# A graph layer on one core: the first stage is split anew between VectorE and ScalarE, two biases become one-row products, and loads of x go between stores of P

## The chip, the cores and the metric

The kernel runs on one core of one Trainium2 chip. The metric is the device time of one execution in microseconds (us); lower is better.

## The reference

One message-passing layer over N = 12500 nodes with D = 128 features and E = 200000 edges that are sorted by receiver:

```python
h = jnp.maximum(_layernorm(x, axis=-1), 0.0)
rel_inputs = jnp.concatenate([h[src], h[dst], edge_attr_128], axis=-1)
rel_effects = relu(rel_inputs @ re_w1 + re_b1) @ re_w2 + re_b2      # re_w1: 384 x 256, re_w2: 256 x 128
agg_effects = jax.ops.segment_sum(rel_effects, dst, num_segments=12500)
effect_inputs = jnp.concatenate([h, agg_effects], axis=-1)
x = x + relu(effect_inputs @ ea_w1 + ea_b1) @ ea_w2 + ea_b2         # ea_w1: 256 x 256, ea_w2: 256 x 128
```

All in float32. The biases are b1 (re_b1), b2 (re_b2), c1 (ea_b1) and c2 (ea_b2). Another encoder of the reference (oe_w1 and its like) is computed there and not used.

## The kernel before

The first layer of the edge network is taken apart: `P = h @ w1a + b1` is computed once for each node and stored to DRAM, so that an edge gathers the 1 KB row of its sender. `Q = h @ w1b` is made for a window of 128 nodes when a group of edges needs it, and the part of the edge's own features is multiplied by `w1c`, which is split into two parts (whi, wlo).

**First stage (nodes).** The nodes are cut into 98 tiles of 128 and 25 quads of four tiles (the last has empty tiles). x stays in SBUF as `x_all`, and SyncE loads it in six parts (`load_x`, line 320; the parts begin at quads 0, 2, 5, 10, 15 and 20). For each quad, in this order:

- VectorE takes the mean and variance of four tiles (`take_stats`, line 808; `aggregate`, line 818).
- ScalarE takes the root of the variances (`take_std`, line 634). VectorE inverts it (line 824) and computes the shift, minus mean times the inverse, for four tiles (`take_shift`, line 830).
- ScalarE normalises the four tiles with one Relu each (`normalise`, line 642), into `h_quad`.
- TensorE transposes the four tiles (line 1021) into PSUM. ScalarE copies them to `hT`, one of four buffers (line 659), and SyncE copies them within the chip to `hT_all` (`keep`, line 348).
- TensorE multiplies by w1a (line 1030; four products, each in two passes). VectorE adds b1, of which every partition holds a copy, in two halves (`take_P`, line 838) into `P_out`, one of four buffers, and SyncE stores the quad to `P_dram` (`store_P`, line 354).
- GpSimd adds c2 to x_all (`add_bias`, line 562), so that the last sum of the kernel adds x and c2 at once.

Between the quads VectorE also prepares the edge stage (`stage0`): the receivers of each group of 1792 edges minus the group's first (`count_locals`, lines 765 to 769), their largest and smallest (`take_range`, lines 773 and 774), a flag that tells whether every group fits in a window of 128 nodes (`find_faults`, line 780 on), and the same numbers in another order as bf16 (`turn_rows`, line 791). SyncE stores these two tables (`local`, `local_row`). The order of SyncE's queue is that of its code: loads of x, receivers, single receivers, the last rows of x, weights, and then `keep` and `store_P` alternately.

**Edge stage.** 112 groups of 14 tiles of 128 edges; two tiles are a pair, and there are 784 pairs. GpSimd gathers 128 rows of P with each instruction (`gather`, line 582), two groups ahead at most; it begins when all stores of P and of the locals have landed. For a pair TensorE transposes the edge features (line 1096) and multiplies (lines 1114 to 1118), VectorE adds the gathered rows (line 908), ScalarE and VectorE split the result into a high and a low part (lines 716 and 935), and TensorE sums over the edges of a receiver (lines 1145 and 1146). For each group TensorE makes Q (`make_Q`, line 1052). Fifteen groups behind, the node network runs for each tile (`node_slot`; its last product is at line 1084, its last sum at line 898), in slots between the pairs. After the last group the last tiles remain.

The code that waits for the receivers and makes Q, for one:

```python
def make_Q(g):
    pe.wait_ge(hTw_sem[g.k % 2], 16 * g.uses(2))
    nc.tensor.matmul(node_bank[1][:, 0:HID], hTw[:, g.k % 2, :], w1b[:, :], start=True, stop=True).then_inc(s.Qw_ps, 1)
```

## Time and profile before

| | |
|---|---|
| median of 3 runs | 2113.25 us (2107.11 to 2113.73) |
| the profiled execution, its own time | 2107.57 us |
| its span, first to last instruction | 2105.8 us |
| TensorE (PE) busy | 1892.4 us, 90% |
| VectorE (DVE) busy | 1760.3 us, 84% |
| ScalarE (ACT) busy | 1519.0 us, 72% |
| GpSimd (POOL) busy | 1521.3 us, 72% |
| DMA, mean over the span | 220 GB/s |

The page comes from one execution; a busy share is the share of the span in which the engine had an instruction running. Matmuls are pipelined, so that their durations overlap, and a busy TensorE is not one at its peak. A releaser behind "<-" is what ended the idle time of an engine in front of an instruction.

### The profile page before, as it was taken

To read this page: it belongs to the slowest core of one execution; us is meant where nothing else is said; L and a number is where in the kernel's file an instruction comes from. 1 tells how busy PE (TensorE), PEld (TensorE's weight loads), DVE (VectorE), ACT (ScalarE), POOL (GpSimd) and SP (SyncE) were. 2 spreads that over 40 slices of the span, in tenths; PEclk is the share of its full clock that TensorE was granted. 3 is DMA by queue.
4 is the path that set the end of the run, shared out by engine and by line. 5 is a ranking of instruction groups with operands and counts; after the bars stand their busy time and mean duration, and the time that the engine had idled before them with its cause. 6 is when DMAs were issued, how large, how long until landed. Compare 5 with 4: busy or idle time off the path is not lost.

```text
span 2105.8 us, 58711 instructions
## 1 busy us (share of the span) xinstructions
PE 1892.4 (90%) x14932; PEld 1814.6 (86%) x14932; DVE 1760.3 (84%) x3874; ACT 1519.0 (72%) x3792; POOL 1521.3 (72%) x1608
## 2 busy tenths in 40 slices
PE   4769888899999999999999999999999999999997
PEld 3568888888999998999999899899998988998996
DVE  6968888888888888888888888888888888888885
ACT  4647666677777777777777777777777777777774
POOL 2467777777777777777777777777777777777773
PEclk9989999999999999999999999999999999999998
DMA  7777677777777777777777777777777777777773
GB/s 231 271 247 218 208 211 217 211 214 221 224 221 222 221 223 221 222 221 223 222 222 221 221 225 221 223 220 225 219 224 223 220 222 218 226 222 223 225 226 94
DMA packets 257544, 462.79 MB, mean 220 GB/s; under 512 B 72772, under 2 KB 172652, under 8 KB 257500
## 3 DMA queue, kind: packets, MB, share of 16 engines
q1 hardware_dynamic: 181804, 256.34, 39.1%
q0 software_dynamic: 75264, 205.62, 33.9%
q10 hardware_dynamic: 432, 0.33, 0.1%
q8 instruction: 17, 0.28, 0.1%
q14 instruction: 27, 0.22, 0.0%
HBM read 397.39 MB, written 50.83 MB: 213 GB/s over the span
## 4 chain that ended last, share of the span: by engine, by line
PE 26%; POOL 26%; DMA 20%; issue 13%; DVE 10%; SPq 2%; ACT 1%; POOLq 1%; DVEq 0%; ACTq 0%
POOL area L582 26%; DMA area<-P_dram,idx 18%; PE bank L1114 3%; PE bank L1118 3%; PE bank L1115 3%; PE bank L1117 3%; PE bank L1116 3%; DVE bank L908 3%; DVE hlo L935 2%; PE bank L1145 2%; PE bank L1146 2%; PE bank L1096 2%; DMA e_in<-in_edge_attr 2%; DVE elo L919 2%; DVE oh L927 1%
## 5 line engine op out<-in xcount | busy, mean ns | idle before, releaser
L582 POOL DMA_INDIRECT area<-P_dram,idx x1568 | 1482.8, 946 | 486.5 <-issue 431.4
L716 ACT ACTIVATE hhi<-bank 128x512 fp32r<-128x512 f32 x784 | 473.2, 604 | 428.7 <-DVE bank L908 320.9
L908 DVE TENSOR_TENSOR bank<-bank,area 128x512 f32<-128x512 f32 x784 | 544.2, 694 | 172.8 <-DMA area<-P_dram,idx 153.5
L935 DVE SCALAR_TENSOR_TENSOR hlo<-bank,hhi 128x512 fp32r<-128x512 f32 x784 | 538.0, 686 | 6.0 <-ACT hhi L716 0.3
L1114 PE MATMUL bank<-whi,ehi 128*128 128x256 f32 x1568 | 507.6, 324 | 31.6 <-DVE hlo L935 31.1
L1145 PE MATMUL bank<-hhi,oh 128*128 128x258 f32 x1568 | 475.6, 324 | 0.0
L1118 PE MATMUL bank<-Qlo,ohT 128*128 128x256 f32 x1568 | 444.6, 284 | 0.0
L1117 PE MATMUL bank<-Qhi,ohT 128*128 128x256 f32 x1568 | 444.6, 284 | 0.0
L1115 PE MATMUL bank<-wlo,ehi 128*128 128x256 f32 x1568 | 444.3, 283 | 0.0
L1116 PE MATMUL bank<-whi,elo 128*128 128x256 f32 x1568 | 443.6, 283 | 0.0
L919 DVE TENSOR_TENSOR elo<-bank,ehi 128x256 fp32r<-128x256 f32 x784 | 329.8, 421 | 105.1 <-ACT ehi L710 94.3
L1146 PE MATMUL bank<-hlo,oh 128*128 128x258 f32 x1568 | 413.8, 284 | 0.0
L1096 PE MATMUL bank<-ident,e_in 128*128 128x128 f32 x1568 | 305.3, 277 | 117.4 <-DVE oh L927 103.1
L680 ACT ACTIVATE dist<-row,minus_part 128x256 f32<-128x256 bf16 x784 | 392.3, 500 | 17.1 <-DMA row<-local_row_dram 17.1
L720 ACT ACTIVATE ohT<-dist,one_col 128x256 fp32r<-128x256 f32 x784 | 394.5, 503 | 0.0
L1114 PEld LDWEIGHTS bank<-whi,ehi 128*128 128x128 f32 x1568 | 298.7, 190 | 60.6 <-issue 57.2
L927 DVE TENSOR_TENSOR oh<-bank,col 128x256 fp32r<-128x256 f32 x784 | 325.8, 416 | 0.0
L1096 PEld LDWEIGHTS bank<-ident,e_in 128*128 128x128 f32 x1568 | 190.3, 141 | 139.5 <-DVE elo L919 116.2
L1145 PEld LDWEIGHTS bank<-hhi,oh 128*128 128x128 f32 x1568 | 302.1, 193 | 2.9
L1146 PEld LDWEIGHTS bank<-hlo,oh 128*128 128x128 f32 x1568 | 301.1, 192 | 2.9
L710 ACT CAST ehi<-bank 128x256 fp32r<-128x256 f32 x784 | 291.3, 372 | 14.6 <-PE bank L1118 6.7
L1115 PEld LDWEIGHTS bank<-wlo,ehi 128*128 128x128 f32 x1568 | 301.1, 192 | 0.0
(74 smaller groups left out, 2267.7 us busy)
## 6 DMA issues: line engine op xcount, KB each, us to landing
e_in<-in_edge_attr SPq DMA_DIRECT2D x112, 896.0 KB
row<-local_row_dram SPq DMA_DIRECT2D x112, 448.0 KB, 5.2
area<-P_dram,idx POOLq DMA_INDIRECT x1568
sums_dram<-zeros SPq DMA_DIRECT2D x116, 129.0 KB
win<-sums_dram SPq DMA_DIRECT2D x112, 129.0 KB
sums_dram<-win_out SPq DMA_DIRECT2D x112, 129.0 KB
P_dram<-area SPq DMA_DIRECT2D x25, 512.0 KB, 3.4
S_in<-sums_dram SPq DMA_DIRECT2D x98, 129.0 KB
```

The source lines that it names most:

```text
L582: nc.gpsimd.indirect_dma_start(out=P_in[:, b, t, :], out_offset=None, in_=P_dram[:, :], in_offset=bass.IndirectOffsetOnAxis(ap=idx[:, g.k ...
L716: nc.scalar.activation(hhi[:, v.k % 2, :, 0:HID], pre[v.k % 2], ACT.Relu).then_inc(s.hi_ok, 1)
L908: nc.vector.tensor_tensor(pre[b], pre[b], P_in[:, g.k % 2, 2 * at:2 * at + 2, :], ALU.add).then_inc(s.pre_ok, 1)
L935: nc.vector.scalar_tensor_tensor(hlo[:, b, :, 0:HID], pre[b], 0.0, hhi[:, b, :, 0:HID].bitcast(f32), ALU.max, ALU.subtract).then_inc(s.lo_ ...
L1096: mm = nc.tensor.transpose(eT_bank[u.k % 2][:, t * L:(t + 1) * L], e_in[:, g.k % 2, 2 * at + t, :], ident[:, :])
L1114: nc.tensor.matmul(o, ehi[:, b, of_tile], whi[:, :], start=True, stop=False)
L1115: nc.tensor.matmul(o, ehi[:, b, of_tile], wlo[:, :], start=False, stop=False)
L1116: nc.tensor.matmul(o, elo[:, b, of_tile], whi[:, :], start=False, stop=False)
L1117: nc.tensor.matmul(o, ohT[:, b, t, :], Qhi[:, g.k % 2, :], start=False, stop=False)
L1118: mm = nc.tensor.matmul(o, ohT[:, b, t, :], Qlo[:, g.k % 2, :], start=False, stop=True)
L1145: nc.tensor.matmul(o, oh[:, b, t, :], hhi[:, b, t, :], start=(at == 0 and t == 0), stop=False)
L1146: mm = nc.tensor.matmul(o, oh[:, b, t, :], hlo[:, b, t, :], start=False, stop=(at == PAIRS - 1 and t == 1))
```

## The change

In the first stage VectorE normalises with one instruction for each tile, (x - mean) * inverse, and the Relu moves into ScalarE's copy out of PSUM, which now writes `hT_all` itself; `hT`, `keep` and the shift are gone. ScalarE also moves P out of PSUM, without b1. b1 and c2 are held in one partition and are added by one-row products (ones x bias) in `make_Q` and at the end of the node network; GpSimd's `add_bias` is gone. The loops of the first stage are written out. SyncE loads x for quads 0 to 9 ahead of the receivers, which come in 96, 15 and 1 rows, and the other three parts of x ahead of the stores of P of quads 0, 3 and 8. One reduction over |local - 63.5|, taken by ScalarE, replaces the two. `turn_rows` comes in two halves; the iota, wlo and the flag are done within the stage.

```diff
-        hT = of_stage1[...]
-        hT_bank, P_bank = [bank[0], bank[3]], [bank[1:3], bank[4:6]]
+        hT_bank, P_bank = bank[6:8], [bank[2:4], bank[4:6]]
...
# SyncE
-                load_x(0)
-                sp.dma_start(recv[0:NG - 1, :], dst[0:(NG - 1) * GE].rearrange("(g e) -> g e", e=GE)).then_inc(s.dst_in, 16)
+                for c in range(3):
+                    load_x(c)
+                sp.dma_start(recv[0:96, :], dst[0:96 * GE].rearrange("(g e) -> g e", e=GE)).then_inc(s.dst_in, 16)
+                sp.dma_start(recv[96:NG - 1, :], dst[96 * GE:(NG - 1) * GE].rearrange("(g e) -> g e", e=GE)).then_inc(s.dst_in, 16)
                 sp.dma_start(recv[NG - 1:NG, :], dst[TAIL0:E].rearrange("(g e) -> g e", e=GE)).then_inc(s.dst_in, 16)
-                for c in range(1, NXC):
-                    load_x(c)
...
-                run(sp, NQ + 1, node_step, 4, [rounded(2, 10, 4), rounded(11, NQ, 4)])
+                for q in range(NQ):
+                    if q in (0, 3, 8):
+                        load_x(3 + (0, 3, 8).index(q))
+                    if q == 8:
+                        load_x_rest()
+                    if q == 11:
+                        store_locals()
+                    store_P(Step(q))
...
# GpSimd
-                    nc.gpsimd.tensor_tensor(x_all[:, q.span(QUAD), :], x_all[:, q.span(QUAD), :],
-                                            c2_all[:, :].unsqueeze(1).to_broadcast([L, QUAD, D]), ALU.add).then_inc(s.x_biased, 1)
...
# ScalarE
-                    for t in range(QUAD):
-                        h = nc.scalar.activation(h_quad[...], x_all[...],
-                                                 ACT.Relu, bias=shift[:, q.k % 2, t:t + 1], scale=rstd[:, q.k % 2, t:t + 1])
+                def keep_hT(q):
+                    act.wait_ge(s.hT_ps, q + 1)
+                    nc.scalar.activation(hT_all[:, q * QUAD * L:(q + 1) * QUAD * L], hT_bank[q % 2][:, :], ACT.Relu).then_inc(s.hT_ok, 1)
+
+                def take_P(q):
+                    for half in range(2):
+                        act.wait_ge(s.P_ps, 2 * q + half + 1)
+                        if half == 0 and q >= 4:
+                            act.wait_ge(P_st[q % 4], 16 * (q // 4))
+                        nc.scalar.copy(P_out[:, q % 4, 2 * half:2 * half + 2, :],
+                                       P_bank[q % 2][half][:, :].rearrange("p (t c) -> p t c", t=2)).then_inc(s.P_ok, 1)
+
+                for q in range(3):
+                    take_std(q)
+                for q in range(NQ):
+                    keep_hT(q)
+                    if q >= 1:
+                        take_P(q - 1)
+                    if q + 3 < NQ:
+                        take_std(q + 3)
+                    if q == 4:
+                        act.wait_ge(s.local_ok, 1)
+                        nc.scalar.activation(spread[0:NG, :], local[0:NG, :], ACT.Abs, bias=middle[0:NG, 0:1]).then_inc(s.spread_ok, 1)
...
# VectorE
+                def normalise(q):
+                    dve.wait_ge(s.rstd_ok, q + 1)
+                    dve.wait_ge(s.agg_ok, QUAD * (q + 1))
+                    if q >= 2:
+                        dve.wait_ge(s.hT_ps, q - 1)
+                    for t in range(QUAD):
+                        n = q * QUAD + t
+                        h = nc.vector.tensor_scalar(h_quad[:, q % 2, t, :], x_all[:, n, :], mv[:, n, 0:1], rstd[:, n:n + 1],
+                                                    ALU.subtract, ALU.mult)
+                    h.then_inc(s.h_ok, 1)
+
+                stage0 = {2: place_iota, 3: count_locals, 5: take_most, 6: find_faults,
+                          8: lambda: turn_rows(0), 10: lambda: turn_rows(1), 13: split_w1c, 20: take_flag}
+                for q in range(NQ):
+                    invert_std(q)
+                    normalise(q)
+                    if q + 3 < NQ:
+                        take_stats(q + 3)
+                        aggregate(q + 3)
+                    if q in stage0:
+                        stage0[q]()
...
# TensorE
-                    nc.tensor.matmul(node_bank[1][:, 0:HID], hTw[:, g.k % 2, :], w1b[:, :], start=True, stop=True).then_inc(s.Qw_ps, 1)
+                    nc.tensor.matmul(node_bank[1][:, 0:HID], hTw[:, g.k % 2, :], w1b[:, :], start=True, stop=False)
+                    nc.tensor.matmul(node_bank[1][:, 0:HID], ones[0:1, :], b1_row[:, :], start=False, stop=True).then_inc(s.Qw_ps, 1)
...
                         for k in range(2):
-                            mm = nc.tensor.matmul(node_bank[0][:, 0:D], U[:, k, :], u2[:, k, :], start=(k == 0), stop=(k == 1))
-                        mm.then_inc(s.o_ps, 1)
+                            nc.tensor.matmul(node_bank[0][:, 0:D], U[:, k, :], u2[:, k, :], start=(k == 0), stop=False)
+                        nc.tensor.matmul(node_bank[0][:, 0:D], ones[0:1, :], c2_row[:, :], start=False, stop=True).then_inc(s.o_ps, 1)
```

How instructions move on SyncE's queue, from its beginning to the first stores. In the names, `area` is the memory of the first stage (the receivers, P_out). Before:

```order
L320 DMA x_all<-in_x 128x8x128
L323 DMA area<-in_dst 111x1792
L324 DMA area<-in_dst 1x1792
L320 DMA x_all<-in_x 128x12x128
L320 DMA x_all<-in_x 128x20x128 x3
L320 DMA x_all<-in_x 128x17x128
L328 DMA begins<-in_dst 1x111x1
```

Now, the whole first stage of the same queue (seven loads of weights and two of lists, which stand between the first two pieces, are left out):

```order
L319 DMA x_all<-in_x 128x8x128
L319 DMA x_all<-in_x 128x12x128
L319 DMA x_all<-in_x 128x20x128
L323 DMA area<-in_dst 96x1792
L324 DMA area<-in_dst 15x1792
```

```order
L319 DMA x_all<-in_x 128x20x128
L346 DMA P_dram<-area 128x4x256 x3
L319 DMA x_all<-in_x 128x20x128
L346 DMA P_dram<-area 128x4x256 x5
L319 DMA x_all<-in_x 128x17x128
L332 DMA x_all<-in_x 84x128
L346 DMA P_dram<-area 128x4x256 x3
L351 DMA local_dram<-area 112x1792
L353 DMA local_row_dram<-area 112x1792
L346 DMA P_dram<-area 128x4x256 x14
```

Half of the parts of x now stand behind the receivers, the weights and stores of P, and no copy of hT is left between the stores.

VectorE, one quad in the steady part. Before:

```order
L824 RECIPROCAL area<-area 128x4
L838 TENSOR_TENSOR area<-bank,b_all 128x512
L830 SCALAR_TENSOR_TENSOR area<-area 128x4
L808 BN_STATS area<-x_all 128x6 x4
L838 TENSOR_TENSOR area<-bank,b_all 128x512
L818 BN_AGGR area<-area 128x2 x4
```

Now, quads 4 and 5 with what follows them:

```order
L800 RECIPROCAL area<-area 128x4
L809 TENSOR_SCALAR e_in<-x_all,area 128x128 x4
L790 BN_STATS area<-x_all 128x6 x4
L796 BN_AGGR area<-area 128x2 x4
L800 RECIPROCAL area<-area 128x4
L809 TENSOR_SCALAR e_in<-x_all,area 128x128 x4
L790 BN_STATS area<-x_all 128x6 x4
L796 BN_AGGR area<-area 128x2 x4
L747 TENSOR_REDUCE area<-area 112x1
```

The two sums with b1 and the shift have left the engine, and the four normalisations (into h_quad, which lies in `e_in`) have come in.

## Rows read from the trace of the kernel before

**Rows 1.** The page: its head, and the gather's group of part 5.

```profile
span 2105.8 us, 58711 instructions
...
L582 POOL DMA_INDIRECT area<-P_dram,idx x1568 | 1482.8, 946 | 486.5 <-issue 431.4
```

**Rows 2.** Timeline of POOL: first and last gather (start us, us, what, idle before).

```profile
115.39 1.10 POOL L582 DMA_INDIRECT area<-P_dram,idx  x1 [9.05 <-DMA P_dram<-area]
...
2074.70 0.95 POOL L582 DMA_INDIRECT area<-P_dram,idx  x1 [0.30 <-issue]
```

**Rows 3.** The gather's line: its engine's idle time (us, times), then who waited for it.

```profile
  DVE bank L908: 46.0, 151
...
  DVE bank L908: 153.5, 102
```

**Rows 4.** Stretches of the first stage: us, busy (instructions) by engine, PEclk, DMA share, GB/s.

```profile
8.50:18.00 9.50, 1.08 (x4) 0.71 (x4) 1.51 (x10) 1.91 (x6) 1.26 (x1) 1.00 0.50 118
...
24.00:32.00 8.00, 6.71 (x24) 5.29 (x24) 7.79 (x19) 3.63 (x10) 3.26 (x2) 1.00 1.03 292
...
56.00:100.00 44.00, 35.26 (x159) 26.78 (x159) 42.44 (x165) 31.55 (x82) 16.67 (x14) 0.92 0.74 262
```

**Rows 5.** The same view, 700 us of the edge stage (40 groups); PE comes first.

```profile
300.00:1000.00 700.00, 645.59 (x5178) 624.67 (x5177) 596.23 (x1266) 517.76 (x1291) 529.37 (x561) 0.99 0.73 219
```

**Rows 6.** Timeline of VectorE, one quad of the first stage.

```profile
91.64 0.87 DVE L808 BATCH_NORM_STATS2 area<-x_all 128x6 f32<-128x128 f32 x4
...
93.95 0.87 DVE L830 SCALAR_TENSOR_TENSOR area<-area 128x4 f32<-128x4 f32 x1
94.92 0.87 DVE L808 BATCH_NORM_STATS2 area<-x_all 128x6 f32<-128x128 f32 x4
```

**Rows 7.** Timeline of ScalarE and TensorE, one quad of the first stage.

```profile
48.09 0.59 ACT L659 COPY e_in<-bank 128x512 f32<-128x512 f32 x1
48.19 0.60 PE L1021 MATMUL bank<-ident,e_in 128*128 128x128 f32 x4
...
48.57 0.30 ACT L634 ACTIVATE area<-area,eps_col 128x4 f32<-128x4 f32 x1
...
48.81 1.99 PE L1030 MATMUL bank<-w1a,e_in 128*128 128x256 f32 x8
```

**Rows 8.** Timeline of VectorE and of SyncE's queue, the first loads.

```profile
5.61 0.87 DVE L808 BATCH_NORM_STATS2 area<-x_all 128x6 f32<-128x128 f32 x4 [4.62 <-DMA x_all<-in_x]
...
21.40 0.88 DVE L808 BATCH_NORM_STATS2 area<-x_all 128x6 f32<-128x128 f32 x4 [11.21 <-DMA x_all<-in_x]
...
30.97 3.73 SPq L328 DMA_DIRECT2D begins<-in_dst  x1
...
40.62 0.60 SPq L348 DMA_DIRECT2D hT_all<-e_in  x1
```

**Rows 9.** Timeline of VectorE: the last sum of P with b1.

```profile
109.30 0.69 DVE L838 TENSOR_TENSOR area<-bank,b_all 128x512 f32<-128x512 f32 x1 [0.17 <-PE bank L1030]
```

**Rows 10.** DMA issues of the first 116 us: KB each, median us to landing.

```profile
P_dram<-area SPq DMA_DIRECT2D x25, 512.0 KB, 3.4
```

**Rows 11.** Groups of VectorE by line, first 116 us: busy us, mean ns of one | idle.

```profile
L818 DVE BATCH_NORM_AGGREGATE area<-area 128x2 f32<-128x6 f32 x100 | 9.3, 156 | 0.2
L791 DVE CAST area<-area 112x1792 bf16<-112x1792 f32 x1 | 4.1, 4144 | 0.0
L824 DVE RECIPROCAL area<-area 128x4 f32<-128x4 f32 x25 | 4.1, 162 | 1.7 <-ACT area L634 1.7
...
L773 DVE TENSOR_REDUCE area<-area 112x1 f32<-112x1792 f32 x1 | 2.0, 1986 | 0.0
...
L767 DVE TENSOR_SCALAR area<-area 112x1792 f32<-112x1792 int32 x1 | 1.2, 1154 | 0.0
```

**Rows 12.** TensorE's product for Q by its line (ns min/median/max), and from the chain's end.

```profile
L1052 PE MATMUL bank<-w1b,hTw x224: 377/380/764, 119.0 to 2052.1; 128*128 128x256 f32 x112
...
2102.25 1.24 PE bank L1084 x4
```

More of the change, by code:

```diff
@@ L144, in bass_gnn_preln_layer_kernel @@
         most = early(1)
-        least = early(1)
         outside = early(4)
@@ new lines, in transpose_h, with make_P @@
+                def transpose_h(q):
+                    pe.wait_ge(s.h_ok, q + 1)
+                    if q >= 2:
+                        pe.wait_ge(s.hT_ok, q - 1)
+                    for t in range(QUAD):
+                        mm = nc.tensor.transpose(hT_bank[q % 2][:, t * L:(t + 1) * L], h_quad[:, q % 2, t, :], ident[:, :])
+                    mm.then_inc(s.hT_ps, 1)
+                def make_P(q):
+                    pe.wait_ge(s.hT_ok, q + 1)
+                    for half in range(2):
+                        if q >= 2:
+                            pe.wait_ge(s.P_ok, 2 * (q - 2) + half + 1)
+                        for t in range(2):
+                            n = q * QUAD + 2 * half + t
+                            mm = nc.tensor.matmul(P_bank[q % 2][half][:, t * HID:(t + 1) * HID],
+                                                  hT_all[:, n * L:(n + 1) * L], w1a[:, :], start=True, stop=True)
+                        mm.then_inc(s.P_ps, 1)
@@ L1036, in node_step @@
+                for q in range(NQ):
+                    transpose_h(q)
+                    if q >= 1:
+                        make_P(q - 1)
+                    if q == 16:
                         pe.wait_ge(s.faults_ok, 1)
[L1037 to L1039 removed]
+                        nc.tensor.matmul(flag_bank, ones[:, :], faults[:, :], start=True, stop=True).then_inc(s.flag_ps, 1)
```

271 lines of the change are left out of this document (86 added, 185 removed).

## The prediction

> **What bounds the kernel now.** I read the page first, for the span, the shares and the costliest groups; then the timeline of GpSimd's queue, for where its work begins and ends; then who waits for it; then the first 116 us by line and by stretch.
>
> The largest group outside TensorE is the row gather of the edge stage: 1568 instructions, 946 ns each, with 431.4 us of "issue" between them [rows 1]. The first starts at 115.39 us and the last at 2074.70 [rows 2]. That is 1959.3 us for 1567 steps, 1.250 us a gather, 17.5 us for a group of 14. All waits of that queue for the adds that free its buffers sum to 46.0 us in 151 waits, 0.30 each, which is the gap that stands between any two gathers anyway; the adds, in turn, waited 153.5 us for gathers [rows 3]. So the gathers run freely from first to last, and the compute follows. The span has three parts: 115.4 us until the first gather, 1959.3 us of gathers, and 31.1 us after the start of the last one. Only what moves the first gather, or slows the compute below the gathers' pace, or lengthens the tail, can change the time.
>
> The first gather waited for the last stores of P [rows 2]. The last sum for them on VectorE ended at 109.99 [rows 9], so 5.4 us lie between the end of the last eviction and the first gather. In that first stage VectorE repeats every 3.28 us (94.92 less 91.64), 0.87 of it in a 4-element operation [rows 6]. Earlier it stood idle for 11.21 us, until the second load of x had landed [rows 8].
>
> **The change part by part.** A step is one quad (512 nodes); there are 25.
>
> *VectorE.* Out go two sums of P with b1 (0.69 us [rows 9]), the shift (the 0.87 above) and one of two reductions; in come four normalisations of 128 elements. The nearest row from above is a statistics instruction, four of which take 0.87 [rows 6]; from below it is the wide tensor_scalar, 1154 ns for 1792 elements, which is 0.64 ns an element [rows 11], so 0.08 us for 128 and nothing fixed. Four cost 0.33 to 0.87; I take 0.7, nearer the upper one, since its size is the same. With reciprocal 0.16, statistics 0.87, aggregation 0.37 [rows 6, 11] and 0.1 of hand-over (my guess) the step is 2.2 us.
>
> *ScalarE.* A step becomes three moves of 128x512 at 0.59 and one root at 0.30 [rows 7]: 2.1 us, instead of four normalisations, a move and a root.
>
> *TensorE.* Unchanged: transposes start at 48.19, products at 48.81 and last 1.99 [rows 7]. With the next transposes starting as the last product drains, that is 2.4 us a step. So the three engines need 2.2, 2.1 and 2.4 us, and TensorE becomes the slowest in the stage.
>
> *Insertions on VectorE.* The wide tensor_scalar 1.2, one reduction 2.0, the cast of rows 4.1 in two halves [rows 11]. The reduction now also waits for ScalarE's wide Abs, which I price at the 0.64 to 1.0 ns an element of the neighbouring rows, 1.1 to 1.8 us, and which stands in front of that engine's next move of rows. Together some 9 us, of which VectorE's own slack of 0.2 a step hides about half: 4 to 5 us.
>
> *The loads.* x for quads 0 to 9 now goes first: 2.62 MB. In the stretch from 24 to 32 us the queue moved x alone at 292 GB/s with a share of 1.03, so 284 at full share [rows 4]: 9.2 us, done at about 12. VectorE's 11.2 us of waiting shrink to 1 or 2; its first normalisation starts near 11.5 and the first P leaves ScalarE near 16.5. The receivers, 0.8 MB, follow as 96, 15 and 1 rows. Today they go as 111 rows, and in their stretch, 8.5 to 18 us, the DMA engines are half busy at 118 GB/s [rows 4]. The Trainium skill ("DMA: Bandwidth & Descriptors", section "Why a DMA increments its semaphore by 16 and not by 1") says that a load runs on the largest number of engines up to 16 that divides its rows: 3 for 111, 16 for 96; the trace's half-busy stretch agrees. I take 2.3 us for them at full rate; were they as slow as today, everything behind them would come 8 us later.
>
> *The queue behind.* After the receivers SyncE issues the 111 single receivers (3.73 us) and then weights and lists (34.70 to 40.62, 5.9 us) [rows 8]. So the load of quads 10 to 14 starts near 14.1 + 3.7 + 5.9 = 23.7 us, and the first store of P behind it. Copying hT within the chip (25 x 256 KB) is gone from this queue, as ScalarE writes hT_all itself. In the stretch with only stores and copies the queue moved 262 GB/s at a share of 0.74, 353 at full share [rows 4]; a P store of 512 KB [rows 10] is then 1.5 us and lands 1.9 later. From 23.7 the queue must move x for quads 10 to 24 (3.8 MB, 13.3 us), P for quads 0 to 10 (16.3 us) and the two tables of locals (1.2 MB, 3.4 us): 56.7. P of quad 11 then lands at 60.1 and frees the buffer that quad 15 needs. Ten more quads, 15 to 24, the first at 60.8, the others at TensorE's 2.4: 82.4. The engines alone would be there at 16.5 + 24 x 2.4 + 4 = 78. I take 82.4, since queue and engines both have to be obeyed. The first gather starts 5.4 later, at 87.8, which is **27.6 us earlier**.
>
> *The one-row passes.* Each group gets a b1 product of 256 columns, two passes; each node tile a c2 product of 128 columns, two passes. The row of the same shape is 380 ns [rows 12]. The Trainium skill ("TensorE: Matmul & The Clock Gate", section "Why this matters for your kernels") says that a product over 32 rows takes as long as one over 128. If that carries to one row, the passes cost full price; a price by rows would be nearly nothing. My sum takes the full price from our rows: at most 2 x 0.38 + 2 x 0.31 x 98/112 = 1.3 us a group by durations, and about half of it by spacing, since products overlap. TensorE is idle 54.4 of 700 us over 40 groups [rows 5], 1.36 us a group by the same overlapping account. So they fit beside the gathers: nothing. If that cover were gone they would cost 112 x 0.65 to 1.3 = 73 to 146 us. In the tail nothing covers them: the last two tiles run one after the other, four passes in 1.24 us [rows 12], so two more are 0.6 a tile by duration; I take 0.5, **1.0 us for two**.
>
> *Nothing:* the small loads of b1 and c2 (behind the first x), the earlier iota, wlo and flag work on VectorE (in its slack behind TensorE; without it, they are part of the 4 to 5 us), and GpSimd's sums over x, which were done before the last P.
>
> **Sum.** 2107.57 (the profiled execution) - 27.6 + 1.0 = 2081.0. That execution is 5.7 below the median of the three runs (2113.25) and at the low end of their spread of 6.6 us; for a median of new runs I add 2: **2083 us**.
>
> **Rivals.**
> - *The engines, not the queue, set the stage's end* (78 or less), if x and P share the queue better than I think. First gather at 77 to 83: 2071 to 2077. For it: 3.4 us of my path are locals that needn't all lie there.
> - *The stage ends late*, first gather at 95 to 105: the normalisation costs 0.29 each, the reduction waits for Abs, P's buffers run out after every load of x. VectorE alone would then need 2.6 a step; 2089 to 2098. For it: the order on SyncE lets a store of P wait behind 1.3 MB of x three times.
> - *The one-row passes end the cover of the edge stage.* TensorE's step also contains the wait of ScalarE for Qhi, which now comes one product later. It decides from 17.5 us of compute a group; today's is 16.2 at most. With half the price uncovered, 112 x 0.33 = 37 us more: 2120, **slower**; with all of it, 2154. Against it: gathers never wait, and the adds wait for gathers 102 times [rows 3].
> - *No change*: the store of the last quad isn't what releases the gathers, but the lists or locals are, or a later start is made up by slower gathers. Against it: the wait of 9.05 us names P [rows 2].
>
> **How the numbers follow.** Forecast (first gather at 83 to 95): 0.68. Engines alone: 0.11. Late stage: 0.13. Passes uncovered: 0.05. No change: 0.03. The range goes from 2072 to 2098, from the early rival's values to the late one's, with the 6 us by which runs of one kernel differ. 0.3% is 6.3 us, about what a measurement can tell from no change: faster 0.92, same 0.04, slower 0.04.
>
> **What would show it.** First gather near 88 us; 1.25 us between gathers, waits on the adds still 0.3; no wait of VectorE over 2 us before 20 us, and a GB/s row without the hole at 8.5 to 18; four normalisations in about 0.7; steps of 2.4 in the second half of the stage; ScalarE waiting for P_dram stores at quads 4 to 15 and hardly later; TensorE's idle share in the edge stage down by about half a us a group. Wrong would be: a last P ready before 76 or after 90, a gather queue that waits for adds by whole us, or a tail over 33 us.

## The result and the profile after

The changed kernel takes 2084.45 us, the median of four runs (2080.93 to 2084.86). The kernel before, measured beside it, takes 2111.66 (2107.11 to 2113.73, four runs). The ratio is 0.987, 95% interval 0.985 to 0.9891: 1.3% or 27 us faster. The profiled execution took 2080.93 us, its span is 2079.2.

The head of the page and the group of the gathers, which answer [rows 1]:

```profile
span 2079.2 us, 58978 instructions
PE 1998.7 (96%) x15352; PEld 1851.6 (89%) x15352; DVE 1750.1 (84%) x3898; ACT 1523.9 (73%) x3743; POOL 1485.4 (71%) x1584
...
L562 POOL DMA_INDIRECT area<-P_dram,idx x1568 | 1482.7, 946 | 536.2 <-issue 461.6
```

The timeline of GpSimd around its first and its last gathers, which answers [rows 2] (columns: start, duration, engine, line, operation, tile, count, idle time before and its releaser):

```profile
86.79 1.10 POOL L562 DMA_INDIRECT area<-P_dram,idx  x1 [58.77 <-DMA P_dram<-area]
...
2046.03 0.95 POOL L562 DMA_INDIRECT area<-P_dram,idx  x1 [0.30 <-issue]
```

The kernel falls into the same three parts. The first gather starts at 86.79 instead of 115.39, 28.6 us earlier. From first to last gather it is 1959.24 us, as before (1959.3). What follows the start of the last gather is 33.1 us (2079.2 less 2046.03) instead of 31.1. So 2107.57 - 28.6 + 2.0 = 2081.0, and the profiled execution says 2080.93. The whole gain lies in the first stage, and of what lies behind it only the tail takes 2 us back.

The timeline of VectorE in that stage, at its start and in its middle (x4: four instructions under one row). It answers [rows 6] and [rows 8]:

```profile
5.61 0.87 DVE L790 BATCH_NORM_STATS2 area<-x_all 128x6 f32<-128x128 f32 x4 [4.61 <-DMA x_all<-in_x]
...
8.33 0.87 DVE L790 BATCH_NORM_STATS2 area<-x_all 128x6 f32<-128x128 f32 x4 [0.26 <-DMA x_all<-in_x]
...
9.72 1.12 DVE L809 TENSOR_SCALAR e_in<-x_all,area 128x128 f32<-128x128 f32 x4
...
27.13 2.02 DVE L747 TENSOR_REDUCE area<-area 112x1 f32<-112x1792 f32 x1 [1.37 <-ACT area L636]
...
65.29 1.11 DVE L809 TENSOR_SCALAR e_in<-x_all,area 128x128 f32<-128x128 f32 x4
66.32 0.86 DVE L790 BATCH_NORM_STATS2 area<-x_all 128x6 f32<-128x128 f32 x4
67.22 0.38 DVE L796 BATCH_NORM_AGGREGATE area<-area 128x2 f32<-128x6 f32 x4
67.51 0.14 DVE L800 RECIPROCAL area<-area 128x4 f32<-128x4 f32 x1
67.69 1.11 DVE L809 TENSOR_SCALAR e_in<-x_all,area 128x128 f32<-128x128 f32 x4
```

Three things are to be seen. The wait for the second load of x, 11.21 us before the change, is 0.26 now. A step is 67.69 less 65.29, which is 2.40 us, instead of 3.28; neighbouring steps have 2.41. And in the middle rows no idle time stands in brackets: VectorE works without a gap, so it is the engine that sets the pace. Four normalisations take 1.03 us from start to start of the next kind (65.29 to 66.32), more than any other part of the step.

SyncE's queue, its first issues (the duration is that of the issue, not of the transfer):

```profile
0.80 3.81 SPq L319 DMA_DIRECT2D x_all<-in_x  x3
...
9.88 0.85 SPq L327 DMA_DIRECT2D begins<-in_dst  x1
...
16.73 0.79 SPq L319 DMA_DIRECT2D x_all<-in_x  x1
```

The load of quads 10 to 14 (the last row) is issued at 16.73, not at 23.7. The issue of the single receivers starts at 9.88 and takes 0.85 us instead of 3.73 [rows 8]. It does not wait for the transfers ahead of it: from 0 to 9.88 us the DMA engines moved 225 GB/s, which is 2.2 MB, and the loads ahead of it are 2.62 MB of x and 0.8 MB of receivers.

Three stretches by engine (busy us of PE, PEld, DVE, ACT, POOL, then granted clock, DMA share, GB/s) answer [rows 4] and [rows 5]:

```profile
8.50:18.00 9.50, 5.79 (x19) 4.59 (x20) 9.22 (x53) 2.66 (x8) 0.00 (x0) 1.00 1.07 244
...
56.00:85.00 29.00, 25.97 (x134) 20.73 (x132) 19.59 (x106) 20.60 (x42) 0.00 (x0) 1.00 0.73 253
300.00:1000.00 700.00, 685.76 (x5363) 640.53 (x5362) 600.15 (x1269) 525.39 (x1299) 529.37 (x561) 1.00 0.73 221
```

The hole in the transfers is filled: 244 GB/s in place of 118. In the edge stage TensorE's idle time over 700 us has fallen from 54.4 to 14.2 us, yet the gathers have kept their pace.

ScalarE's list of waits in the stage (us in total, times, longest us) holds no store of P:

```profile
ACT area L623 <- PE bank L974: 15.1, 45, 1.1
ACT hT_all L616 <- PE bank L964: 9.0, 6, 2.4
ACT L611 <- DVE area L796: 7.0, 1, 7.0
ACT area L611 <- DVE area L796: 0.9, 1, 0.9
```

The last move of P ends at 82.80, and the first gather starts 4.0 us later.

### The profile page after: what moved, and what is told of

It reads as the page before. It is cut to its first block, busy times and chain, and to the rows that moved or that the text cites. A ratio compares the mean times of both kernels' runs of the same rounds, so it can differ in the third digit from the quotient of the medians.

```text
span 2079.2 us, 58978 instructions
## 1 busy us (share of the span) xinstructions
PE 1998.7 (96%) x15352; PEld 1851.6 (89%) x15352; DVE 1750.1 (84%) x3898; ACT 1523.9 (73%) x3743; POOL 1485.4 (71%) x1584
## 4 chain that ended last, share of the span: by engine, by line
POOL 37%; PE 30%; issue 14%; DMA 9%; DVE 7%; POOLq 1%; ACT 1%; SPq 0%; DVEq 0%; ACTq 0%
POOL area L562 37%; DMA area<-P_dram,idx 8%; PE bank L1062 3%; PE bank L1093 3%; PE bank L1063 3%; PE bank L1066 3%; PE bank L1064 3%; PE bank L1065 3%; PE bank L1094 3%; PE bank L1044 2%; DVE bank L856 2%; DVE hlo L883 1%; DVE e_in L809 1%; PE bank L1032 1%; PE bank L1000 1%
## 5 line engine op out<-in xcount | busy, mean ns | idle before, releaser
L1093 PE MATMUL bank<-hhi,oh 128*128 128x258 f32 x1568 | 463.7, 317 | 0.0
L1065 PE MATMUL bank<-Qhi,ohT 128*128 128x256 f32 x1568 | 439.4, 280 | 0.0
L655 ACT ACTIVATE dist<-row,minus_part 128x256 f32<-128x256 bf16 x784 | 390.4, 498 | 12.7 <-DMA row<-local_row_dram 12.7
L1044 PE MATMUL bank<-ident,e_in 128*128 128x128 f32 x1568 | 301.1, 274 | 22.3 <-DVE oh L875 15.6
L1064 PEld LDWEIGHTS bank<-whi,elo 128*128 128x128 f32 x1568 | 299.2, 191 | 0.0
```

Source lines behind the costliest of these rows:

```text
L1064: nc.tensor.matmul(o, elo[:, b, of_tile], whi[:, :], start=False, stop=False)
L1065: nc.tensor.matmul(o, ohT[:, b, t, :], Qhi[:, g.k % 2, :], start=False, stop=False)
L1093: nc.tensor.matmul(o, oh[:, b, t, :], hhi[:, b, t, :], start=(at == 0 and t == 0), stop=False)
```

## The experiments

Twelve kernels ran (there is no e6), in four groups, each with the kernel before beside it. That kernel had medians of 2108.91 (with e1 to e4), 2110.21 (e5 to e9), 2113.46 (e10 to e12) and 2109.15 us (e13). These differ by up to 4.6 us, so a row is compared with the row of after by its distance from the kernel before of its own group, and not by its median alone: after is 27.2 us below, e1 4.1, e2 15.5, e3 25.7, e4 21.6, e5 31.2, e8 29.7, e10 28.9, e11 31.0 and e13 32.8. "First gather", "gathers" and "tail" are the three parts of the span in the one profiled execution of each kernel, in us.

| kernel | median us (range, runs) | ratio, 95% interval | first gather | gathers | tail |
|---|---|---|---|---|---|
| after | 2084.45 (2080.93 to 2084.86, 4) | 0.987 (0.985 to 0.9891) | 86.79 | 1959.24 | 33.1 |
| e1: old kernel, new order of loads | 2104.77 (2102.9 to 2109.65, 10) | 0.9978 (0.9969 to 0.9988) | 112.24 | 1963.29 | 32.36 |
| e2: new kernel, old order | 2093.37 (2092.17 to 2099.26, 4) | 0.9923 (0.9906 to 0.994) | 99.53 | 1963.68 | 34.29 |
| e3: all of x ahead | 2083.2 (2082.74 to 2083.42, 4) | 0.9877 (0.986 to 0.9893) | 88.88 | 1959.52 | 32.90 |
| e4: receivers as 111 rows | 2087.29 (2086.7 to 2087.79, 4) | 0.9897 (0.988 to 0.9913) | 93.24 | 1959.05 | 32.87 |
| e5: no b1, no c2 | 2079.03 (2077.54 to 2079.56, 4) | 0.9852 (0.9836 to 0.9869) | 86.89 | 1959.23 | 29.59 |
| e7: four more one-row products | 2350.04 (2 runs) | 1.1136 (1.1113 to 1.1158) | 86.70 | 2199.75 | 61.35 |
| e8: biases in full tiles | 2080.51 (2079.57 to 2081.09, 4) | 0.9859 (0.9843 to 0.9876) | 86.86 | 1959.21 | 31.73 |
| e9: P moved by VectorE | 2106.18 (1 run) | none, one run | 110.64 | 1960.42 | 33.36 |
| e10: GpSimd adds c2 | 2084.56 (2079.69 to 2085.78, 4) | 0.9866 (0.985 to 0.9883) | 88.20 | 1959.06 | 30.68 |
| e11: GpSimd normalises one tile in four | 2082.43 (2081.79 to 2082.78, 4) | 0.9853 (0.9837 to 0.987) | 83.31 | 1964.06 | 33.64 |
| e12: e7's products with full rows | 2161.47 (2 runs) | 1.0228 (1.0208 to 1.0249) | 87.40 | 2013.37 | 59.04 |
| e13: e8 and e11 together | 2076.36 (2074.18 to 2078.26, 5) | 0.9846 (0.9832 to 0.9859) | 82.55 | 1959.44 | 31.85 |

### e1 and e2: the order of loads alone, and all but the order

e1 puts the new order of SyncE's loads into the old kernel, e2 the old order into the new one:

```diff
-                load_x(0)
-                sp.dma_start(recv[0:NG - 1, :], dst[0:(NG - 1) * GE].rearrange("(g e) -> g e", e=GE)).then_inc(s.dst_in, 16)
+                for c in range(3):
+                    load_x(c)
+                sp.dma_start(recv[0:96, :], dst[0:96 * GE].rearrange("(g e) -> g e", e=GE)).then_inc(s.dst_in, 16)
+                sp.dma_start(recv[96:NG - 1, :], dst[96 * GE:(NG - 1) * GE].rearrange("(g e) -> g e", e=GE)).then_inc(s.dst_in, 16)
```

> The kernel before with the new order of the first loads alone: x for quads 0 to 9 ahead of the receivers, which come as 96, 15 and 1 rows; the rest of x right behind them. If the first wait of VectorE (11.2 us for the second load of x) is a part of the gain by itself, the first gather comes at 104 to 107 instead of 115.4, and the time falls by 8 to 11 us. Rival: SyncE's queue, which issues loads until 40 us and only then copies hT and stores P, sets the stage; then the four buffers fill and the first gather comes at 111 to 115, 0 to 4 us less.

> The changed kernel with the old order of loads: x for quads 0 and 1, receivers as 111 and 1 rows, all other x, single receivers, weights, then stores of P alone. The work on the engines is the new one. If the order gives 9 to 11 us of the 27, the first gather comes at 96 to 98 instead of 86.8 and the time is 9 to 11 us over the changed kernel. Rival: the engines catch up, since P is stored without x in between, and it is 0 to 4 us.

The new order brings the old kernel's first gather only 3.2 us forward (115.39 to 112.24), as the rival in e1's expectation had it (111 to 115). Its reason, full buffers, is not seen: VectorE waits for no store of P in e1. In the new kernel it is worth 12.7 (99.53 to 86.79), or 11.7 by the distances from before; the 9 to 11 expected for e2 were too few. VectorE's waits in the first 40 us of e1 say where the rest went:

```profile
DVE area L767 <- DMA area<-in_dst: 7.1, 1, 7.1
DVE area L810 <- DMA x_all<-in_x: 5.7, 2, 4.7
```

Before, VectorE waited 15.8 us for x. Now it waits 5.7 for x and 7.1 for the receivers, 3.0 less in all. The old code asks for the receivers early in the stage; in the new code they are asked for behind quad 3, when they have landed. So the order needed its partner, a later place for the work on the receivers. (No kernel moves that place alone; that the wait moved is what the rows show.) With the old order the wait is all there, in e2's timeline of VectorE:

```profile
21.06 0.87 DVE L788 BATCH_NORM_STATS2 area<-x_all 128x6 f32<-128x128 f32 x4 [12.82 <-DMA x_all<-in_x]
```

### e3: all of x ahead of the stores of P

```diff
+                for c in range(3, NXC):
+                    load_x(c)
...
-                    if q in (0, 3, 8):
-                        load_x(3 + (0, 3, 8).index(q))
```

> The changed kernel with all of x loaded right behind the receivers and no load between the stores of P. The prediction's term was a queue that is full from the load of quads 10 to 14 on, with stores of P behind loads of x; by it nothing changes in total (the same bytes), the first gather stays within 2 us of 86.8, but ScalarE waits for stores at other quads. Theory from the trace: the queue has slack and VectorE sets the stage with 2.41 us a quad; then it is within 2 us too, provided that the first stores, which now wait behind 3.8 MB of x until about 30 us, free their buffers before quad 4 needs them at 27 us; they don't quite, so 1 to 4 us later. Rival: the weights and stores come so late that it costs 8 us or more.

First gather at 88.88, 2.1 us later; by the distances from before e3 is 1.5 us slower than after, less than the intervals can tell. The wait that my forecast had put into the changed kernel does exist here, in ScalarE's waits:

```profile
ACT area L623 <- DMA P_dram<-area: 7.5, 1, 7.5
```

A store of P that lies behind the rest of x holds up ScalarE for 7.5 us, once; 2.1 us reach the end of the stage. Loading x between the stores removes the wait.

### e4: the receivers as 111 rows again

```diff
-                sp.dma_start(recv[0:96, :], dst[0:96 * GE].rearrange("(g e) -> g e", e=GE)).then_inc(s.dst_in, 16)
-                sp.dma_start(recv[96:NG - 1, :], dst[96 * GE:(NG - 1) * GE].rearrange("(g e) -> g e", e=GE)).then_inc(s.dst_in, 16)
+                sp.dma_start(recv[0:NG - 1, :], dst[0:(NG - 1) * GE].rearrange("(g e) -> g e", e=GE)).then_inc(s.dst_in, 16)
```

> The changed kernel with the receivers as 111 and 1 rows, behind x for quads 0 to 9 as in the change. If 111 rows run on 3 of the 16 DMA engines, this load takes 10 to 12 us instead of some 4, what stands behind it comes 6 to 8 us later, the locals wait on VectorE for 1 to 4 us at quad 3, and the first gather comes 1 to 6 us later. If the number of rows doesn't matter, nothing changes (within 1 us).

The first gather comes at 93.24, 6.4 us later. Stretches of e4 by engine, to be read against after's 1.07 and 244 GB/s, and 1.09 and 286:

```profile
8.50:18.00 9.50, 5.86 (x19) 4.66 (x20) 9.22 (x53) 2.67 (x8) 0.00 (x0) 1.00 0.57 174
18.00:24.00 6.00, 4.26 (x23) 3.45 (x21) 1.69 (x12) 4.29 (x10) 0.00 (x0) 1.00 0.51 140
```

and its VectorE, which in after had no such wait:

```profile
23.81 0.15 DVE L738 CAST area<-area 112x1 f32<-112x1 int32 x1 [4.24 <-DMA area<-in_dst]
```

Half-busy engines until the receivers are in are what a load on a few engines looks like. Here the trace agrees with the rule of the Trainium skill ("DMA: Bandwidth & Descriptors", section "Why a DMA increments its semaphore by 16 and not by 1") that the prediction drew on; the price is 6.4 us of the first gather and 5.6 of the distance from before, near the 8 that the prediction named and just above the 1 to 6 expected for e4.

### e5: without the one-row products

The products for b1 in the edge stage and for c2 are left out; the kernel computes without these two biases.

```diff
-                    nc.tensor.matmul(node_bank[1][:, 0:HID], ones[0:1, :], b1_row[:, :], start=False, stop=True).then_inc(s.Qw_ps, 1)
...
-                        nc.tensor.matmul(node_bank[0][:, 0:D], ones[0:1, :], c2_row[:, :], start=False, stop=True).then_inc(s.o_ps, 1)
```

> The changed kernel without the one-row passes, so that b1 and c2 are left out of the result. The profile of the change has TensorE busy 96% instead of 90%, and VectorE's waits for gathers down from 153.5 to 60.0 us. If the passes alone did that and the gathers still cover them, TensorE goes back to about 90% and the waits to 130 to 160 us, the gathers still take 1959 to 1964 us, and the time falls only by the tail, 33.1 to about 31.3: 1.5 to 2 us under the changed kernel. Rival: the passes cost something in the edge stage too, and the time falls by over 5 us.

The gathers do not change (1959.23 against 1959.24), so the edge stage covers all of their cost; only the tail becomes shorter, by 3.5 us where at most 2 were expected. The passes themselves are 1.5 of it (see the tail in the section on the prediction). From 300 to 1000 us:

```profile
300.00:1000.00 700.00, 644.20 (x5204) 624.23 (x5203) 595.22 (x1268) 518.88 (x1297) 529.36 (x561) 0.99 0.73 221
```

TensorE's busy time is 41.6 us lower than after (685.76), for 40 groups, 1.04 us a group.

### e7 and e12: four more products a group, of one row and of 128

What does a one-row product cost once the cover is used up? e7 adds four products of zeros, with one row each, to every group, as shown. e12 has `ones[:, :], zeros[:, 0:HID]` in their place, 128 rows, and gives b1 and c2 full tiles as well, zero but for their first row.

```diff
+                    for _ in range(4):
+                        nc.tensor.matmul(node_bank[1][:, 0:HID], ones[0:1, :], zeros[0:1, 0:HID], start=False, stop=False)
```

> The changed kernel with four more one-row products of 256 columns with zeros in each group (eight more passes), the same result. Priced at the 0.31 us to the next matmul that the change's trace has for such a pass, this is 2.5 us a group. By spacing TensorE is taken 14.9 of the 17.5 us of a group in the change, so it would come to 17.4 and just fit: 0 to 30 us more. If the account by durations were right (no slack beyond 0.1 to 0.4 us), the edge stage would be bound by TensorE and the time rise by 112 x 2.1 to 2.4, 240 to 270 us.

> The four more zero products a group of e7, now with 128 rows of ones and zeros instead of one; b1 and c2 too lie in the first row of a full tile, the other rows zero. Theory: e7's 266 us came of TensorE's clock, which fell to half behind each burst of one-row passes; full rows keep the clock, and TensorE, at 96% before, gets 392 groups x 4 more products at some 0.12 us or less in spacing: TensorE's time grows by 190 us at most over a span where it had some 80 to 140 us of idle time, the granted clock stays above 0.97 and the time comes to 2084 to 2200, well under e7's 2350. Rival: e7's time was the products' own, the clock a by-product: the time stays within 30 us of 2350.

e7 takes 266 us more than after, e12 77 us. Both make the edge stage wait for TensorE: GpSimd waits 304.8 us in 275 waits for the adds in e7 and 134.3 in 289 in e12. But most of e7's price is not that of four products. Its TensorE around one burst:

```profile
1007.21 1.99 PE L1001 MATMUL bank<-zeros,ones 1*128 1x256 f32 x8
1009.04 0.65 PE L1002 MATMUL bank<-b_row,ones 1*128 1x256 f32 x2
1009.62 0.58 PE L1095 MATMUL bank<-hhi,oh 128*128 128x258 f32 x1
1010.00 0.42 PE L1096 MATMUL bank<-hlo,oh 128*128 128x258 f32 x1
1010.22 0.42 PE L1095 MATMUL bank<-hhi,oh 128*128 128x258 f32 x1
```

and e12's:

```profile
1002.82 1.89 PE L1005 MATMUL bank<-zeros,ones 128*128 128x256 f32 x8
1004.54 0.59 PE L1006 MATMUL bank<-b_row,ones 128*128 128x256 f32 x2
1004.79 0.47 PE L1099 MATMUL bank<-hhi,oh 128*128 128x258 f32 x1
1005.10 0.28 PE L1100 MATMUL bank<-hlo,oh 128*128 128x258 f32 x1
```

Among themselves the products cost nearly the same: eight passes in 1.99 and in 1.89 us. Behind them two things differ. The first product of the ordinary kind starts 0.58 us after L1002 with one row, and 0.25 us after L1006 with full rows. And then e7's ordinary products last 0.42 us and start 0.21 us apart, where e12's last 0.28: e7's stretches show the granted clock.

```profile
1007.20:1009.60 2.40, 2.40 (x11) 1.77 (x10) 0.28 (x1) 0.03 (x1) 1.79 (x3) 0.97 0.97 360
1009.60:1012.60 3.00, 3.00 (x15) 2.98 (x15) 1.85 (x5) 2.04 (x5) 1.67 (x2) 0.50 0.95 329
300.00:1000.00 700.00, 698.74 (x5006) 656.72 (x5005) 534.63 (x1121) 465.51 (x1147) 484.01 (x513) 0.93 0.65 198
```

Behind a burst of ten one-row passes the clock is granted at 0.50, 1.2 GHz, although TensorE is busy without a gap. Over the stretch of 700 us it is 0.93. The mean over e7's whole span is 0.924 and over e12's 0.992. As an estimate, the clock then takes 0.076 x 2347.8 = 178 us from e7 and 0.008 x 2159.8 = 17 from e12, 161 more. The later start of the next product is 0.33 x 112 = 37, and the products themselves 0.10 x 112 = 11. These sum to 209, beside the 189 that lie between e7 and e12, so that the clock is by far the largest term and the exact shares stay open.

So e7's first expectation (0 to 30 us more) missed. Its time lies in the 240 to 270 us of the other account, that by durations, but not for that account's reason, as e12 has the same number of products. The theory on record for e12 held: the single rows and the clock behind them, and not the number of products, make most of it. In the changed kernel itself, with one b1 product a group, the clock stays at 1.00 from 1009.6 to 1012.6 us as well as over the 700 us. Why the clock falls behind one-row passes is not settled.

### e8: b1 and c2 in full tiles

As in after, but b1_row and c2_row have 128 rows, zero but for the first, and the products read all of `ones`.

> The changed kernel with b1 and c2 in row 0 of tiles of 128 rows that are otherwise zero, and 128-row products with the full tile of ones: the same columns and passes, the same result. In the change a one-row pass of 128 columns is followed by the next matmul after 0.207 us, a full one after 0.111; in the tail at the lower clock two take 0.74 us and four full ones 1.22. If a single row is what makes a pass dearer, the full ones need 0.11 and 0.22 us, TensorE's busy share falls from 96% towards 92%, and the tail is 0.2 to 0.6 us shorter; the time is the same within 1 us. If it is something else (the change of weights, the last pass of a sum), nothing of it changes.

```profile
300.00:1000.00 700.00, 665.39 (x5383) 642.62 (x5381) 600.32 (x1273) 520.62 (x1303) 529.37 (x561) 1.00 0.73 221
```

The same work with 128 times the rows takes 20.4 us less of TensorE in these 700 us (685.76 for one row) and 1.4 us less in the tail, where 0.2 to 0.6 were expected. TensorE's busy share falls from 96% to 93%. Of the 41.6 us that the one-row passes cost there, half was due to their shape. By the distances from before e8 is 2.5 us faster than after, within what the intervals leave open. The groups of TensorE by line, first after, then e8 (busy us, mean ns of one):

```profile
L1000 PE MATMUL bank<-b_row,ones 1*128 1x256 f32 x224 | 78.3, 429 | 0.0
```

```profile
L1003 PE MATMUL bank<-b_row,ones 128*128 128x256 f32 x224 | 67.1, 381 | 0.0
```

### e9: VectorE moves P, as before

```diff
-                        nc.scalar.copy(P_out[:, q % 4, 2 * half:2 * half + 2, :],
+                        nc.vector.tensor_copy(P_out[:, q % 4, 2 * half:2 * half + 2, :],
```

> The changed kernel with P moved out of PSUM by VectorE (a plain copy in halves, without b1), as in the kernel before, and not by ScalarE. VectorE's step of 2.41 us gets two copies of 0.6 to 0.7 more: 3.6 to 3.8 a quad. If VectorE sets the stage, the first gather comes at 110 to 118 instead of 86.8 and the time rises by 24 to 31 us, so that nearly all the gain is gone; if the queue (as the prediction had it) or TensorE set it, the rise is under 20 us.

VectorE's timeline:

```profile
81.31 1.12 DVE L799 TENSOR_SCALAR e_in<-x_all,area 128x128 f32<-128x128 f32 x4
...
83.54 1.25 DVE L808 COPY area<-bank 128x512 f32<-128x512 f32 x2
...
84.91 1.11 DVE L799 TENSOR_SCALAR e_in<-x_all,area 128x128 f32<-128x128 f32 x4
```

The step grows to 3.60 us, by the whole 1.2, and the first gather comes 23.9 us later. Were a queue or another engine the bound, with slack for VectorE, part of the 1.2 would have been hidden in each step. The last normalisation starts at 100.64 instead of 75.04, 25.6 us later, and the last P is out of PSUM at 106.64 instead of 82.80, 23.8 later. The difference of 1.8 lies at the end of the stage: in after TensorE is then further behind VectorE, with 7.8 us from the last normalisation to the last P against 6.0 in e9. This is one run without a ratio, so it is the parts of its profile that count.

### e10 and e11: work for GpSimd

e10 lets GpSimd add c2 to x_all again, behind each quad's normalisation, without the c2 product. e11 lets it normalise the fourth tile of each quad:

```diff
+                    nc.gpsimd.tensor_scalar(h_quad[:, q % 2, QUAD - 1, :], x_all[:, n, :], mv[:, n, 0:1], rstd[:, n:n + 1],
+                                            ALU.subtract, ALU.mult).then_inc(s.hp_ok, 1)
...
-                    for t in range(QUAD):
+                    for t in range(QUAD - 1):
```

> GpSimd adds c2 to x_all again, quad by quad behind VectorE's shift as in the kernel before, and the one-row c2 passes are gone; all the rest is as after. It asks whether taking these 15 additions off GpSimd was needed. Theory: two one-core streams of VectorE, the shift and the reduction, are slowed only while both inputs of an instruction come from SBUF together with GpSimd's, and the normalisation, with one input, isn't: VectorE's step of 2.41 us a quad stays under 2.55, the first gather 0 to 3 us later than the 86.8 of after, the tail about 1 us shorter for the missing passes, the time 2082 to 2087. Rival: the collision costs what the shift showed in the kernel before (3.28 against 2.41 us a quad), 0.5 to 0.9 us in each of 15 quads: first gather 94 to 100, the time 2091 to 2098.

> GpSimd normalises the fourth tile of each quad, VectorE the other three. Theory: VectorE's 2.41 us a quad sets the stage, so its step falls by one tile's 0.26 to about 2.15 us, close under TensorE's 2.17: first gather 83 to 85 (2 to 4 us earlier), the time 2079 to 2083. Rival: GpSimd's tile takes longer than VectorE's three together, or slows VectorE through their common port, so that the step stays at 2.4 or grows: first gather 87 to 92, the time 2084 to 2090.

In e10 VectorE's step stays at 2.41 us (its normalisations start at 64.07, 66.48 and 68.89) with GpSimd's sums of 1.27 us, which run beside its statistics: they cost it nothing. The first gather is 1.4 us later and the tail 2.5 shorter. Of the 1.4, 0.8 is there by quad 2, whose statistics start at 9.1 instead of 8.3; the likely cause, not tested, is the added load of c2 into 128 partitions. The distance from before is 28.9 us against 27.2, within the intervals: in the new kernel the sums on GpSimd neither win nor lose.

In the kernel before they did lose time. Its shift reads two operands from SBUF, and so does GpSimd's sum. Here are two shifts of the kernel before and the GpSimd instructions around them:

```profile
36.05 0.15 DVE L830 SCALAR_TENSOR_TENSOR area<-area 128x4 f32<-128x4 f32 x1
...
57.64 0.94 DVE L830 SCALAR_TENSOR_TENSOR area<-area 128x4 f32<-128x4 f32 x1
```

```profile
34.71 1.27 POOL L562 TENSOR_TENSOR x_all<-x_all,c_all 128x512 f32<-128x512 f32 x1 [4.68 <-ACT e_in L642]
37.97 1.27 POOL L562 TENSOR_TENSOR x_all<-x_all,c_all 128x512 f32<-128x512 f32 x1 [1.99 <-ACT e_in L642]
...
57.29 1.27 POOL L562 TENSOR_TENSOR x_all<-x_all,c_all 128x512 f32 x1 [2.08 <-ACT e_in L642]
```

The shift that starts while a sum runs lasts until 58.58, just behind the end of the sum at 58.56 (57.29 + 1.27); the one that starts between two sums takes 0.15 us. It is so throughout: 17 shifts that start within a sum take 0.57 to 0.95 us and end 0.02 behind it, and the eight others 0.15 to 0.17. All 25 take 15.1 us, of which some 11 are this wait. So the 0.87 us of the shift in [rows 6] were not its own work, and of the 0.87 that each step of 3.28 lost in the change (3.28 to 2.41), about 0.7 is a wait that would also have gone with the sums alone. That is an estimate: no kernel leaves the sums out and keeps the shift.

In e11 the first gather is at 83.31, 3.5 us earlier. VectorE's step fell to 2.2; GpSimd needs 0.87 for its tile. VectorE's three tiles take 0.83 us (62.47 to 63.30), where three of after's four would take 0.77, so GpSimd's tile beside them costs a little. By the distances from before e11 is 3.8 us faster than after, still less than the intervals can tell; the profiled execution lost what it had won by slower gathers (1964.06 us, see the last section).

### e13: e8 and e11 together

> The two edits that helped, together: GpSimd normalises the fourth tile of each quad (e11), b1 and c2 lie in the first row of full tiles (e8). Theory: they act in different places and add up: first gather 83 to 84 as in e11, gathers 1959.2 us, or 1964 where they start 1.254 us apart, tail 31 to 32.5 as in e8, so the time is 2076 to 2082, 2 to 5 us under after's 2084.45, and the ratio to before 0.983 to 0.986. Rival: the gathers' rate sets everything after the edge stage and falls with an earlier start, so that the time stays at 2083 to 2086, as e11's profile (gathers 1964 us) could suggest.

The timeline of VectorE:

```profile
61.70 1.00 DVE L826 TENSOR_SCALAR e_in<-x_all,area 128x128 f32<-128x128 f32 x3
...
63.91 1.01 DVE L826 TENSOR_SCALAR e_in<-x_all,area 128x128 f32<-128x128 f32 x3
```

The step is 2.21 us. The first gather is 4.2 us earlier than in after, a little more than expected (82.55 for 83 to 84), and the tail 1.3 shorter, 5.5 together; the two profiled executions differ by 5.3 (2075.6 against 2080.93) and the distances from before by 5.6. The ratios to before are 0.9846 and 0.987 with intervals that overlap, so that the gain over after rests on the parts of the span more than on the ratios. It is the lowest ratio of all kernels tried, and clearly below the kernel before.

## Why the prediction was right, and where it was not

The time was 2084.45 for 2083 forecast, inside the range, and faster as forecast. The division into three parts was right: the gathers run freely, and what moves the first one moves the end. How the first stage is bound was wrong. That the first gather's 87.8 came out so near 86.79 is luck, as it is the sum of several terms that missed in both directions.

- **What sets the first stage.** The prediction let SyncE's queue do it: P's buffers full, P of quad 11 landing at 60.1, ten steps of 2.4 behind it. Nothing of this happened. ScalarE never waited for a store of P (in e3, with x ahead, it did once, 7.5 us). VectorE set the pace; e9 shows it from one side and e11 from the other: 1.2 us more a quad put the end 23.9 us later, 0.2 less put it 3.5 earlier. The failed step is "the load of quads 10 to 14 starts near 23.7". It let the single receivers be issued when the transfers ahead of them had landed (14.1), but SyncE ran ahead of the transfers and issued them at 9.88. It also took their 3.73 us for the price of the instruction. The same instruction took 3.72 us in e2, 2.81 in e3 and 2.00 in e1, with more loads ahead of it, and 0.85 in after and e4: the time goes with what stands ahead of it in the queue. These are 4.2 and 2.9 of the 7.0 us; the 5.9 for weights and lists held (6.0).
- **The normalisation.** Forecast 0.7 us for four, in a range of 0.33 to 0.87; measured 1.03, outside the range, which ended at the statistics instruction of the same size. The late stage's rival named 0.29 each and was nearer in this term (0.26). So VectorE's step was 2.41 instead of 2.2, and it, not TensorE, was the slowest: on its own TensorE steps at 2.17 (products at 74.23 and 76.40 at the end), where I had 2.4.
- **The insertions.** Priced 9 us, half of them hidden. From the first normalisation (9.72) to that of quad 22 (72.57) it is 62.85 us, 22 steps of 2.41 make 53.0: 9.8 us of insertions, none hidden, as the engine that they stand on is the bound. The Abs took 1.78 us, and the reduction waited 1.37 for it.
- **The start.** VectorE's wait shrank to 0.26 (forecast 1 or 2), and the first normalisation came at 9.72 instead of 11.5. With this the sum that really held is 9.72 + 62.85 + 1.1 for quad 22's own normalisation = 73.7; then TensorE works off quads 22 to 24, and the last P leaves ScalarE at 82.80. The forecast's 82.4 stands beside it by terms that cancel.
- **From the last P to the first gather** it is 4.0 us, where I had kept the 5.4 of before.
- **The one-row products** are covered, as forecast: e5's gathers are after's to 0.01 us. My price of 0.65 by spacing a group was low, 1.04 measured as busy time (e5), 0.53 with full rows (e8: 665.39 less 644.20, over 40). The cover that the third rival feared to lose is not lost by one product a group; it is by four more (e12 +77, e7 +266).
- **GpSimd's sums over x** stood under "nothing", since they were done before the last P. In the kernel before they held up the shift for some 11 us in all (see e10). The forecast did not suffer from it, because it added up the new step from its own parts, without the shift.
- **The tail** grew by 2.0 for 1.0 forecast, and its 33.1 us are just over the 33 that I had named as a sign of being wrong. The last product of a tile and what follows it in after:

```profile
2065.44 1.22 PE L1032 MATMUL bank<-u,U 128*128 128x128 f32 x4 [0.46 <-ACT U L674]
2066.59 0.79 PE L1033 MATMUL bank<-c_row,ones 1*128 1x128 f32 x2
2067.86 0.66 PE L1008 MATMUL bank<-ident,S_in 128*128 128x128 f32 x2 [0.47 <-DVE o_out L846]
```

From L1032 to the next tile it is 2.42 us here, 1.70 in the kernel before (2093.51 to 2095.21) and in e5, and 2.12 with full rows (e8). So the two passes cost 0.72 a tile, 1.5 us for two tiles, where I had taken half of what four passes last. The rest of the difference isn't theirs: e5 has the instructions of the kernel before in its tail, and yet takes 29.59 us against 31.1, with a mean granted clock of 0.60 over its last 20 us against 0.54; in after it is 0.50.
- **The loads** were as forecast: the hole at 8.5 to 18 us is gone, and e4 gives 6.4 us as the price of 111 rows, where I had 8.

The order of the loads is worth 12.7 us in the new kernel and 3.2 in the old, P on ScalarE 23.9 in the new one. They do not add to the 28.6 us, since whichever is missing becomes the bound.

## What to carry to other kernels

Price each engine's step from its own instructions and let the slowest of them set the stage, before a queue is blamed: an issue time that is read behind many loads need not be the instruction's own cost. The same holds for an instruction that lasts far longer than its size explains: look at what the other engines do in that moment, as for the shift beside GpSimd's sums. An order of loads pays only if the code also asks for the data in that order; try it with and without its partner. A bias as a product of ones and one row is cheap while TensorE has time to spare; a tile of 128 rows, zero but for one, costs less than the single row, and many single-row products in a burst can cost the clock.

## What was not expected of the hardware

- One-row products are dearer than products of 128 rows. Among themselves both kinds start about 0.22 us apart at 256 columns, which agrees with what the Trainium skill says of 32 rows against 128 ("TensorE: Matmul & The Clock Gate", section "Why this matters for your kernels"); but the first ordinary product behind them starts 0.33 us later (e7 against e12). In e8 the full shape frees 0.51 us a group, for b1 and c2 together.
- Behind ten one-row passes TensorE's clock was granted at 0.50 for the 3.0 us shown, though the engine was never idle. With ten full-row passes (e12) the mean from 300 to 1000 us is 1.00, against 0.93 with one row (e7).
- The gathers of one kernel run at two paces. The last start less the first, over 1567 steps, is 1.2503 us in after (1959.24) and 1.2534 in e11 (1964.06), with the same instructions and no waits. That is 4.8 us of the end, as much as the runs of one kernel mostly differ by: profiled executions with the longer pace are e1's (2109.65, the highest of its ten), e2's (2099.26, the highest of its four) and e11's (2082.78, the highest of its four). The gathers themselves last longer there, 949 ns in the median against 946, which over 1567 steps is 4.7 us. What makes them last longer stays open.
- In the kernel before, a shift of VectorE that starts during a sum of GpSimd, both with two operands in SBUF, ends with that sum: 0.57 to 0.95 us instead of 0.15.
